# TensorE's wait for the second table of expert tiles moves from the fourth tile to the eighth

**Profiler page.** The page is one execution under the profiler, slowest core; times in us unless marked ns, Lnnn a source line. Parts: engine busy times, 40 slices in busy tenths (PEclk is TensorE's granted clock), DMA queues, the critical chain, the costliest instruction groups (busy, mean ns, idle before and its releaser), DMA issues. The chain is left out here.

```text
span 527.4 us, 13035 instructions
## 1 busy us (share of the span) xinstructions
PE 472.0 (90%) x2879; PEld 346.0 (66%) x2880; DVE 395.0 (75%) x1301; ACT 363.8 (69%) x971; POOL 305.0 (58%) x287
## 2 busy tenths in 40 slices
PE   8798888888888887767999999999999999898892
PEld 2344444444444443467999999999999999795330
DVE  2999999999999999876677766666666645452775
ACT  4688888888888888554556665556665656453596
POOL 0005777777777777767765555555555664442740
PEclk9999999999999999788999999999999999999997
DMA  5555666666444443124332232222222222123994
GB/s 190 173 177 186 199 201 201 202 201 199 160 160 163 160 141 127 49 78 124 111 106 78 81 81 72 74 81 80 76 81 77 77 63 59 47 56 107 368 358 134
DMA packets 53848, 70.60 MB, mean 134 GB/s; under 512 B 8346, under 2 KB 32029, under 8 KB 53808
## 3 DMA queue, kind: packets, MB, share of 16 engines
q1 hardware_dynamic: 45392, 53.17, 32.8%
q0 software_dynamic: 8416, 16.99, 9.7%
HBM read 43.56 MB, written 27.03 MB: 134 GB/s over the span
## 5 line engine op out<-in xcount | busy, mean ns | idle before, releaser
L483 POOL DMA_INDIRECT expert_rows<-yres,slot x128 | 152.7, 1193 | 94.2 <-issue 79.3
L501 POOL DMA_INDIRECT expert_out<-yo,fdst x135 | 134.9, 999 | 98.0 <-ACT yo L688 70.3
L918 PE MATMUL ps<-w2s,kv 128*128 x1080 | 135.9, 278 | 0.3 <-issue 0.2
L918 PEld LDWEIGHTS ps<-w2s,kv 128*128 128x128 f32 x1080 | 128.5, 193 | 2.0 <-issue 1.4
L688 ACT ACTIVATE yo<-ps,fw 128x128 f32<-128x128 f32 x135 | 43.4, 364 | 84.4 <-PE ps L918 79.6
L903 PE MATMUL ps<-xb,state_r 128*128 128x256 f32 x672 | 93.4, 288 | 1.0 <-issue 1.0
L675 ACT ACTIVATE kv<-ps 128x512 f32<-128x512 f32 (+1 forms) x158 | 84.9, 539 | 11.5 <-PE ps L899 4.8
L903 PEld LDWEIGHTS ps<-xb,state_r 128*128 128x128 f32 x672 | 83.4, 189 | 1.3 <-issue 1.3
L749 PE MATMUL ps<-xs,wx 128*128 128x512 f32 x160 | 77.6, 601 | 0.9 <-DVE eps L989 0.5
L1009 DVE TENSOR_TENSOR_SCAN state<-dec,kv 128x512 f32<-128x512 f32 x64 | 75.0, 1208 | 0.1
L785 PE MATMUL ps<-state,others_c 128*128 128x512 f32 x128 | 67.7, 634 | 4.9 <-DVE state L1019 2.7
(11 more groups left out here) (143 smaller groups left out, 685.8 us busy)
## 6 DMA issues: line engine op xcount, KB each, us to landing
kv<-values SPq DMA_DIRECT2D x64, 256.0 KB, 3.6
xl<-expert_rows SPq DMA_DIRECT2D x56, 131.0 KB
xs<-x SPq DMA_DIRECT2D x16, 256.0 KB, 4.2
values<-vs SPq DMA_DIRECT2D x16, 256.0 KB, 2.0
state<-expert_out SPq DMA_DIRECT2D x16, 256.0 KB, 4.1
w1s<-expert_out SPq DMA_DIRECT2D x16, 256.0 KB, 4.9
out<-yres SPq DMA_DIRECT2D x16, 256.0 KB, 3.6
expert_out<-yo,fdst POOLq DMA_INDIRECT x135
```

The source lines that it names most:

```text
L483: pool.indirect_dma_start(out=rows, out_offset=bass.IndirectOffsetOnAxis(ap=slot[:, s % 2, m:m + 1], axis=0), in_=yres[:, s * TL + t, :], ...
L501: pool.indirect_dma_start(out=ybuf, out_offset=bass.IndirectOffsetOnAxis(ap=fdst[:, s.of(RB), t:t + 1], axis=0), in_=yo[:, s.of(RB), t, :] ...
L918: mm = nc.tensor.matmul(ps[:, 5 + s.par, t * P:(t + 1) * P], hb[:, s.par, f, t * P:(t + 1) * P], w2s[:, bass.ds(e, 1), f, :].rearrange("p ...
```

**Timings so far.**

- time, median of 3 runs: 528.54 us (527.97 to 532.54)
- the profiled execution: own time, span: 529.19 us, 527.4 us
- mean granted TensorE clock: 0.982
- busy share: TensorE, VectorE, ScalarE, GpSimd: 90%, 75%, 69%, 58%
- granted clock from 235 to 245, 245 to 250, 250 to 260 us: 1.00, 0.66, 1.00
- TensorE busy from 240 to 245, 245 to 250, 250 to 260 us: 2.39, 5.00, 10.00 us
- GpSimd busy from 250 to 260, 270 to 300 us: 7.56, 17.37 us

**Reference program.**

```python
x = L0_attn_inputs
x = _layernorm(x + _L0_attn_ref(x, ...), axis=-1)       # gated linear attention, 16 heads
x = _layernorm(x + _L0_ffn_ref(x, gate_w, w1, w2), axis=-1)

def _L0_ffn_ref(x, gate_w, w1, w2):
    ...
    logits = jnp.einsum('td,ed->te', xt, gate_w)        # 8192 tokens, 8 experts
    w_topk, sel = jax.lax.top_k(logits, 2)
    w_topk = jax.nn.softmax(w_topk, axis=-1)
    combine = zeros.at[arange(T)[:, None], sel].add(w_topk)
    h = jax.nn.silu(jnp.einsum('td,edf->tef', xt, w1))  # 128 -> 512
    y = jnp.einsum('tef,efd->ted', h, w2)               # 512 -> 128
    return jnp.einsum('ted,te->td', y, combine)
```

**Change tried.** The wait for the second piece of the table (`table_sb` at 4) stands ahead of tile 7's step in place of tile 3's, and TensorE's unrolled steps reach to tile 7, so that its loop covers tiles 8 to 43 in place of 4 to 43.

```diff
             def bodyb(s, k):
                 k1, kn = (None,) * 2 if k is None else (k - 1, k + 1)
-                if k == RB - 1:
+                if k == 2 * RB - 1:
                     pe.wait_ge(table_sb, 4)
                 turn_rows(s + 1, kn)
                 hidden(s, k)
...
                 if k != 2:
                     outputs(s - 1, k1)
-            steps(pe, 2, RB, FULL - 1, FULL + RB - 1 - (FULL - 1) % RB - 1, RB, bodyb)
+            steps(pe, 2, 2 * RB, FULL - 1, FULL + RB - 1 - (FULL - 1) % RB - 1, RB, bodyb)
```

**After the run.** Run time stayed within half a per cent, down by 0.49%.

| | before | after |
|---|---|---|
| time, median of 20 runs | 529.25 us (527.89 to 532.92) | 527.55 us (524.14 to 529.22) |
| the profiled execution: own time, span | 529.19 us, 527.4 us | 524.14 us, 522.3 us |
| TensorE busy, 240 to 245 and 245 to 250 us | 2.39, 5.00 us | 4.23, 4.23 us |
| granted clock, the same stretches | 1.00, 0.66 | 1.00, 1.00 |

The ratio to the kernel before is 0.9951, with a 95% interval of 0.9934 to 0.9967; the quotient of the two medians is 0.9968. The changed kernel is a third to half a per cent faster.

What follows compares the result with a forecast made beforehand. The prediction took TensorE to set the pace, at 3.43 us a tile; of a 3.0 us lead at tile 4, 1.64 us would be left at tile 8, so 528.54 - 1.6 = 526.9 us, range 525.3 to 528.9 us.

Steps and rivals of the forecast that it cites:

- the wait was needless where it stood: Before tile 4's rows are turned: TensorE idles 2.61 us for the second table, which no work then due reads.
- its new place costs nothing: At the eighth tile the second table is long there, so the moved wait should cost nothing.
- a lead is cut by returned rows and carried on: GpSimd's backlog keeps VectorE at about the old time; TensorE then sets the pace and carries what is left to the end.
- 1.64 us of the lead: At tile 8: first layer can start at 261.26 us, when its split ends, rather than at 262.90.
- tile 4's lead: At tile 4's first layer: it waits only for VectorE's split, done at 246.19 against 249.19 us, a lead of 3.0 us.
- The cut: Before tile 8: VectorE passes at about the old time, TensorE waits about a microsecond, and 1.64 us of lead are left.
- the one before tile 4: At tile 4's first layer: TensorE waits only for VectorE's split of its rows, done at 246.19 us; no wait size given.
- the idle 2.61 us: Before tile 4's rows are turned: TensorE's idle time until VectorE wrote the second table, which the change removes.
- its sum: Whole kernel: 528.54 less the 1.6 us of lead left gives 526.9 us.
- The other side: Four more unrolled tiles: a 0.96 us stall in each, 3.8 us, giving about 530.7 us; slower by over 1% had chance 0.05.

**Why the prediction was right in its outcome, and where it missed.**

The prediction was 526.9 us, a gain of 1.6 us; the measured medians are 529.25 us before and 527.55 after, a gain of 1.7, and the ratio is 0.9951 (0.9934 to 0.9967), a gain of 2.6.

**The main cause: TensorE no longer stands still for the second table, and so keeps its clock.** In the kernel before, TensorE was idle 2.61 us until VectorE had written that table, ahead of work that doesn't read it, and tile 3's first and tile 2's second layer then ran at a granted clock of 0.66 on average (245 to 250 us), taking 1.94 and 3.33 us; after the change they take 1.69 and 1.95 at 1.00. Counted from tile 2's first layer, tile 11's starts after 31.93 us in place of 33.49, a lead of 1.56 us, and a second profile of the changed kernel gives 1.54. The lead holds to the end of the 256-row tiles. With TensorE's steps 2 to 7 unrolled and the wait left at the fourth tile the ratio was 1.0000 and the wait 2.77 us; with the wait alone moved, to the end of tile 3's step ahead of the old loop, it was 0.9972 (0.9949 to 0.9995) with a lead of 1.89 us. So the move of the wait is the cause, and the unrolling does nothing that shows.

**Right: the wait was needless where it stood, its new place costs nothing, and a lead is cut by returned rows and carried on.** At its new place, ahead of tile 7's step, TensorE has no idle time. The prediction said that VectorE's fields would wait for rows that a backlogged GpSimd returns late, and that 1.64 us of the lead would be left. After the change these waits are 0.48 and 0.63 us, and 1.54 us are left at tile 9. With GpSimd's last four scatters put behind the returns of tiles 2 and 3, both waits were gone and tile 9 followed tile 8 in 3.44 us in place of 4.25.

**Missed: the lead at tile 4, and the tile where it is cut.** The prediction put tile 4's lead at 3.0 us, taking VectorE's split of its rows to end at the old time; it was 2.4 us, because that split ended 7.06 us after tile 2's start in place of 6.50. More than half of this is the first weight copy behind the table, which took 0.73 us in place of 0.43. The slow copy doesn't come from the change: with the wait at its old place and only GpSimd's last scatters later it took 0.73 us too, and with the change and the later scatters 0.43, where the lead at tile 4 was 2.84 us. The cut was forecast before tile 8, where VectorE was to pass at about the old time, with a wait of about a microsecond; but VectorE's fields of tile 6 were done waiting 17.7 us after tile 2's start and not 18.8 as before, tile 8 kept the whole lead, and the cut came before tile 9, with 0.58 us. GpSimd was further on: tile 2's second return started 15.1 us after tile 2's first layer and not 16.1; why wasn't tried. A wait of 0.77 us for split rows before tile 3 was not forecast either; the one before tile 4 was, but not its size. That 1.54 us were left at tile 9, so near the 1.64 read off for tile 8, is in part luck.

**Missed: what the wait was worth, and why.** The prediction spoke of the idle 2.61 us and didn't name the clock, though the slow layers stood in the profile before; they entered its sum only through tile 4's start. With the wait left where it was and three matmuls put into it (in a trace whose first two tiles had run at half clock, so it too is read from tile 2's first layer on), TensorE got past it no earlier, but ran the two layers in 1.66 and 1.95 us at a clock of 1.00, and tile 11 came 1.34 us sooner: most of the 1.56 us, with the wait still there. Its ratio, 0.9975 (0.9949 to 1.0001), fits that size but doesn't exclude 1. The idle time itself was worth about one more microsecond, as the change was 2.38 us ahead at tile 4 and the filled wait 1.34; the late returns took 0.84 us of that away. The Trainium skill, page "TensorE: Matmul & The Clock Gate", section "Part 1: The HAM clock gate (the "warmup" mystery)", says that "the default state is throttled, and activity releases the throttle". The trace agrees: the 2.61 us of standing still were followed by a mean clock of 0.66 of full speed, a mixture of the levels of 1.2 and 2.4 GHz, and with TensorE busy in their place it was 1.00. Not every wait of TensorE had this effect, as the last section shows.

**The other side** of the prediction was that unrolling costs TensorE a stall of 0.96 us in each of four more tiles, which would give 530.7 us. With the unrolling alone no such stall appears, and the ratio is 1.0000.

**Open:** 1.56 us of lead are 0.3% of the time, and the changed kernel's two comparisons gave ratios of 0.49% and 0.44% below 1. The missing microsecond or less isn't explained, and may be none: the medians differ by 1.70 and 1.65 us, 0.32% and 0.31%. The shorter 128-row stage of the first profile is no steady effect: from the first such tile to the first final addition it took 59.56 us there, 61.49 in the second profile of the same kernel and 61.67 before. The same goes for the scatters put later: with the change they gave 0.9923 (0.9896 to 0.9950), more than their lead of 2.51 us, while alone they gave 0.9988 (0.9957 to 1.0020). In both kernels that have them the tiles of 128 rows took less, 49.1 and 49.6 us, against 50.3 to 51.6 in the kernel before, in the changed one and with either half of the change alone; why wasn't tried.

**What to carry to other kernels.**

Put a wait in front of the first instruction that reads what it guards, or as near as the loop allows, and before unrolling for it, look whether the end of the step ahead of the loop will do. Price a wait of TensorE by the slower layers that can follow it too, and not by its idle time alone; if it can't be removed, filling it with matmuls can pay: here it gave back 1.34 of the 1.56 us that removing the wait gave. When one engine gets ahead, look for the first buffer that another engine must give back: here a different order of GpSimd's work made the lead of 1.56 us one of 2.51 us.

**What the runs showed of the hardware.**

TensorE's wait of 2.61 to 2.77 us for the second table was followed by a stretch below full clock in all three traces that have it (a granted clock of 0.66, 0.72 and 0.77 in the lowest 5 us): the next two layers took 5.27, 5.22 and 5.22 us together, against 3.61 to 3.64 at full clock. Waits of 0.77 to 0.96 us ahead of tiles 3 and 4 were not followed by one. The length of a wait doesn't settle it by itself: ahead of the final additions TensorE waited 3.00 us in the kernel before and went on at a granted clock of 1.00 (the first pair of matmuls took 1.12 us), and 3.08 us with the unrolling alone, where it went on at 0.50 (2.07 us). How the 1.6 us split between the two layers differed (1.94 + 3.33, 2.39 + 2.83, 2.46 + 2.76 us).

After the change it was 256.40 - 254.81 = 1.6 us from the end of GpSimd's second transfer of tile 2 to VectorE's release, and 260.19 - 257.39 = 2.8 us for tile 3, if it was the return that VectorE waited for there; the return of a tile isn't done when GpSimd is done with it. The delay isn't fixed: in the kernel before, VectorE passed tile 3's return 2.25 us after GpSimd's end without a wait.

VectorE's weight copy behind the second table took 0.73 us in four of the eight traces and 0.43 in the other four. In the four slow ones it began 0.51 to 0.52 us behind the start of a transfer of GpSimd that ran on beside it; in the four others 0.19 to 0.21 us ahead of one, and that transfer then took 1.05 to 1.10 us in place of 0.97 to 1.00. No run moved the one against the other, so this is what the traces have in common, not a cause that is shown.
